# Second attention of an attention sandwich: register-path additions and copies and the projection's bias on Pool and ScalarE instead of VectorE

## Chip, cores and metric

The kernel runs on one core of a Trainium2 chip, in one launch. The metric is the device time of that launch in microseconds, median of three runs.

## What is computed

Two layers work one after the other on x of 8 batches x 512 tokens x 128 features, both with 16 heads of 8 features:

```python
x = x + _layernorm(_L0_attn_ref(_layernorm(x), Wq, bq, Wk, bk, Wv, bv, Wo, bo))   # causal attention
x = x + _layernorm(_L0_ffn_ref(_layernorm(x), g_info, W_qkv, W_proj, b_proj))     # masked attention
```

The second one, with REG = 5 register tokens at the head of each batch:

```python
sim = (qg_n[None, None] * q_n).sum(-1).mean(-1)
sim = (sim - sim.min()) / (sim.max() - sim.min())
pos = sim > 0.9
logits = jnp.einsum('bqhd,bkhd->bhqk', q * scale, k)
def masked_attn(tok_mask):
    key_mask = jnp.concatenate([jnp.ones((Bx, REG), bool), tok_mask], axis=1)
    a = jax.nn.softmax(jnp.where(key_mask[:, None, None, :], logits, -jnp.inf), axis=-1)
    return jnp.einsum('bhqk,bkhd->bqhd', a, v)
x_pos, x_neg = masked_attn(pos), masked_attn(~pos)
reg_out = (x_pos[:, :REG] + x_neg[:, :REG]) * 0.5
tok_out = jnp.where(pos[:, :, None, None], x_pos[:, REG:], x_neg[:, REG:])
return concatenate([reg_out, tok_out]).reshape(Bx, Nx, Cx) @ W_proj + b_proj
```

A token attends to the keys of its own class and to the registers; a register token needs both results, and their mean.

## The kernel before

Five queues (TensorE, VectorE, ScalarE, Pool, SyncE for DMAs) are written out from one list of steps. `phase("p1_", True)` is the causal attention with everything that prepares both attentions; `phase("p2_", False)` the second attention, in the last 400 us. Each engine walks the same list in `part_work` and issues what a step has for it, so the list fixes the order on every queue; semaphores named in `SIGNALS` tie them together, and each engine waits in its own order.

The second attention works through 8 batches of 16 heads, four heads (one quad) at a time: a turn of the loop is two batches, m = 0 to 7 are its quads, and kb = 0 to 3 the blocks of 128 keys, so a turn has 32 slots. In each slot:

- `S`: scores of a later quad (m + 2), queries by keys, in pairs of PSUM banks (`work`, a ring of two pairs, named "pair"; TensorE L682). VectorE takes the negated row maximum (`nm`, L953) and so frees the pair. Pool splits the finished maxima of a quad into three bf16 terms (L1127 to L1137), TensorE transposes them (`mT`, L699), ScalarE copies them (L867), and a DMA puts them into rows of the operand (L1271).
- `ST`: the transposed scores of this quad with the maxima in them (L710), in a ring of three banks (`st`); ScalarE takes the exponential (L853).
- `PV`: values times exponentials, two slots behind (L735), in the bank `pv`, which ScalarE copies to SBUF after a quad (L862). `OT`: transposes back (L753), which VectorE divides by the sum (L959, L963), into `o_turn`.

Between them stand steps of single batches, at slots given by two tables:

```python
def posted(first):
    return [("reg", first), ("oT", first + 1), ("y", first + 2), ("y_stats0", first + 2), ("y_stats1", first + 3),
            ("x_new0", first + 5), ("x_new1", first + 6)]
POST_ODD = posted(3)
POST_EVEN = posted(19)
NEG_EVEN = [("n_add", 9), ("n_max", 10), ("n_exp", 11), ("n_eT", 12), ("n_o", 13), ("n_sum", 14)]
```

`NEG_ODD` is the same from slot 25. The `NEG` steps are the register path: for the five register queries of all heads (80 rows) `n_add` adds the other class's mask (`pen`) to the stored scores (`sx_all`) into `ext` (L972), `n_max` reduces (L980, L982), `n_exp` takes the exponential on ScalarE (L910), `n_eT` transposes on TensorE (L805), copies to `eT` (L986) and inverts the sum (L987), `n_o` multiplies by the values (L815) and scales (L992), and `n_sum` sums over heads (L822) into `o_neg` (L998). The posted steps finish a batch one batch later: `reg` adds `o_neg` to the first five rows of `o_turn` and halves them (L1005, L1007), `oT` transposes `o_turn` (L763, copy L873), `y` is the projection (L770) and its bias (L1011, into `y_sb`), then come the statistics of the layernorm (L926, L930, L933), Pool's power (L1100), the scaling (`x_new0`, `x_new1`, Pool L1159), the residual addition (Pool L1163) and the store (L1277). In the last batch the scaling and the residual addition are VectorE's (L1028, L1032). A bank of `st` is given back to TensorE by the semaphore that `BANK_READ` names for the step.

Of the kernel before, what the change touches and what calls it, by code (L numbers as in the profile page):

```python
# [19 lines left out]
ALU = mybir.AluOpType  # L20
# [3 lines left out]
B, S, D, H, HD = 8, 512, 128, 16, 8  # L24
REG = 5
NB = S // 128
# [74 lines left out]
def posted(first):  # L101
# [27 lines left out]
           "qbd_ready sx_psum sx_read sim_pool sim_dve post_psum post_read y_psum y_read x_done reg_step out_done "  # L129
# [132 lines left out]
def counts(step, causal):  # L262
# [11 lines left out]
    if k.startswith("split"):  # L274
# [33 lines left out]
        "y": {"y_psum": 1, "y_read": 1},  # L308
# [7 lines left out]
def ring_of(step, causal):  # L316

    if causal:
        return "st" if step.kind == "ST" else "work"
    return "pair" if step.kind == "S" else "st"  # L320

# [6 lines left out]
class Part:  # L328
# [24 lines left out]
    def last_reads(self):  # L353

        reads = {}
        for step, banks in zip(self.steps, self.banks):
            for k, w in enumerate(banks):
                name = BANK_READ[step.kind]
# [20 lines left out]
def build(nc, x, near, rows, tri, far, reg_tables, out):  # L379
    with ExitStack() as ctx:  # L380
# [129 lines left out]
        def apart(eng):  # L510

            eng.sem_inc(held, 1)
# [104 lines left out]
        def phase(tag, causal):  # L617
# [27 lines left out]
            with nc.Block() as block:  # L645
                @block.tensor
                def _(pe):
                    def part_work(part):
# [7 lines left out]
                        def take(step, k):  # L656
# [5 lines left out]
                            name = BANK_READ[step.kind]  # L662
# [168 lines left out]
                def _(act):  # L831
# [8 lines left out]
                    def part_work(part):  # L840
                        up, thru = part.upto, part.through
                        late = None
                        for step in part.steps:
# [63 lines left out]
                            elif kind == "n_exp":  # L907
# [3 lines left out]
                                                     ).then_inc(g["n_exp"], 1)  # L911
                            elif kind == "sx":
# [8 lines left out]
                def _(dve):  # L921
# [13 lines left out]
                    def part_work(part):  # L935
                        up, thru = part.upto, part.through
                        for step in part.steps:
# [28 lines left out]
                            elif kind == "n_add":  # L966

                                par = step.batch % 2
                                dve.wait_ge(g["qk_late%d" % par], up("qk_late%d" % par, step))
                                dve.wait_ge(g["n_eT_psum"], up("n_eT_psum", step))  # L970
                                apart(dve)
                                nc.vector.tensor_tensor(ext[:], sx_all[:, batch, :], pen[:, par, :], ALU.add  # L972
                                                        ).then_inc(g["n_step"], 1)
# [9 lines left out]
                            elif kind == "n_eT":  # L983
                                dve.wait_ge(g["n_eT_psum"], thru("n_eT_psum", step))
                                dve.wait_ge(g["n_o_psum"], up("n_o_psum", step))
                                nc.vector.tensor_copy(eT[:], misc[:, banks[0], 0:NB * XQ]).then_inc(g["n_eT_read"], 1)  # L986
# [8 lines left out]
                            elif kind == "n_sum":  # L995
                                dve.wait_ge(g["reg_step"], up("reg_step", step))
                                dve.wait_ge(g["n_sum_psum"], thru("n_sum_psum", step))
                                nc.vector.tensor_copy(o_neg[:, step.batch % 2, :], misc[0:REG, banks[0], 0:D]  # L998
# [328 lines left out]
```

## Time and profile before

| | |
|---|---|
| time, median of 3 runs | 967.97 us (966.99 to 970.48) |
| the profiled execution: its own time | 965.21 us |
| its span, first to last instruction | 963.5 us |
| mean granted TensorE clock | 0.922 |
| busy: TensorE, VectorE, ScalarE, Pool | 791.0, 720.5, 597.4, 321.9 us |
| second attention | about 563 us to the end of the span |

A TensorE operation counts as busy while it runs in a pipeline with others, so its share overstates it. The granted clock is the share of full speed; 1.00 is 2.4 GHz and 0.50 is 1.2 GHz. "Idle before" is the time that an engine waited ahead of an instruction, with the operation that ended the wait. The chain that ended last goes back from the last instruction, at each step to what released it; it tells which engine's delay would be a delay of the end.

### The profile page before, as it was taken

The page shows a single profiled execution, that of the slowest core. Times are in us where ns is not written, and L with a number is a line of the kernel's source. Part 1 is how long each engine was busy: PE and PEld are TensorE (multiplying, and loading weights), DVE is VectorE, ACT ScalarE, POOL GpSimd, SP SyncE. Part 2 cuts the span into 40 slices and gives each one's busy share as a digit, 9 for nine tenths or more (in the row PEclk, how much of TensorE's full clock was granted, in tenths as well). Part 3 has the DMA queues.
Part 4 walks back from the last instruction along what each step waited for, and adds up shares of the span by engine and source line. Part 5 has one row for each costly group of instructions (what it writes and reads, how often), then busy time and mean ns, then how long its engine had stood idle before and what let it go on. Part 6 is the DMA issues. An engine that isn't in the chain of part 4 may idle for free. (4 is left out here: it accounts for less than half of the span.)

```text
span 963.5 us, 19820 instructions
## 1 busy us (share of the span) xinstructions
PE 791.0 (82%) x6789; PEld 355.5 (37%) x6789; DVE 720.5 (75%) x1374; ACT 597.4 (62%) x1161; POOL 321.9 (33%) x623
## 2 busy tenths in 40 slices
PE   1088998888988888899853369989999999999994
PEld 0044554544544454445322013333333333333332
DVE  4165778796878869586636669898899999999952
ACT  1125776666666666657542048877787878787882
POOL 3233545555445545445334010131213131313120
PEclk9568999899999999999896559999999999999997
DMA  4433312524224252401024130303030303020000
GB/s 130 107 83 75 96 45 63 133 65 113 63 58 115 60 130 68 114 22 48 21 67 110 33 73 2 74 14 75 13 74 14 74 14 74 13 75 13 3 14 12
DMA packets 52000, 58.97 MB, mean 61 GB/s; under 512 B 9062, under 2 KB 43830, under 8 KB 51894
## 3 DMA queue, kind: packets, MB, share of 16 engines
q1 hardware_dynamic: 51420, 57.31, 24.0%
q8 instruction: 55, 0.90, 0.4%
q14 instruction: 45, 0.37, 0.1%
q10 hardware_dynamic: 480, 0.39, 0.1%
HBM read 29.48 MB, written 27.30 MB: 59 GB/s over the span
## 5 line engine op out<-in xcount | busy, mean ns | idle before, releaser
L953 DVE TENSOR_REDUCE nm<-work 128x2 f32<-128x1024 f32 (+4 forms) x608 | 505.2, 878 | 97.2 <-PE work L691 61.1
L853 ACT ACTIVATE E<-st 128x512 f32<-128x512 f32 (+1 forms) x864 | 445.0, 584 | 154.8 <-PE st L710 77.9
L735 PE MATMUL pv<-E,vpad 128*32 128x256 f32 x2048 | 165.5, 396 | 1.9 <-ACT E L853 0.6
L689 PE MATMUL work<-kk,qpad 98*128 98x256 bf16 (+3 forms) x512 | 141.4, 315 | 25.7 <-DMA kk<-k_scr 15.5
L682 PE MATMUL work<-kk,qpad 50*128 50x512 bf16 x512 | 119.0, 408 | 27.0 <-DVE nm L953 19.5
L716 PE MATMUL st<-qpad,kk 101*128 101x256 bf16 (+3 forms) x512 | 122.4, 313 | 22.2 <-DMA qpad<-mT 12.9
L1112 POOL TENSOR_SCALAR_AFFINE_SELECT E<-E 128x512 f32<-128x512 f32 x128 | 81.6, 638 | 155.4 <-ACT E L853 154.9
L710 PE MATMUL st<-qpad,kk 53*128 53x512 bf16 x512 | 127.8, 391 | 3.7 <-ACT E L853 1.5
L744 PE MATMUL pv<-E,vpad 128*32 128x512 f32 (+3 forms) x1024 | 98.7, 458 | 9.7 <-POOL E L1112 5.8
L691 PE MATMUL work<-tri_sb,id 128*128 128x128 bf16 x512 | 100.2, 226 | 0.0
L1127 POOL CAST nms<-nm 128x16 bf16<-128x16 f32 x64 | 12.8, 201 | 211.6 <-DVE nm L953 211.5
L1100 POOL TENSOR_TENSOR rstd<-rstd,mhalf 128x4 f32<-128x4 f32 x32 | 32.5, 1016 | 141.0 <-DVE rstd L933 140.8
L689 PEld LDWEIGHTS work<-kk,qpad 98*128 98x128 bf16 x512 | 51.3, 101 | 67.9 <-issue 21.1
L735 PEld LDWEIGHTS pv<-E,vpad 128*32 128x32 f32 x2048 | 40.8, 108 | 86.2 <-issue 49.1
L710 PEld LDWEIGHTS st<-qpad,kk 53*128 53x128 bf16 x512 | 40.7, 94 | 69.4 <-issue 18.4
L716 PEld LDWEIGHTS st<-qpad,kk 101*128 101x128 bf16 x512 | 42.3, 101 | 60.0 <-ACT E L853 21.6
L691 PEld LDWEIGHTS work<-tri_sb,id 128*128 128x128 bf16 x512 | 52.1, 102 | 21.6 <-issue 12.8
L682 PEld LDWEIGHTS work<-kk,qpad 50*128 50x128 bf16 x512 | 25.4, 94 | 91.0 <-DVE nm L953 42.4
L777 PE MATMUL work<-near_sb,xn 128*128 128x128 f32 x64 | 11.8, 313 | 46.3 <-DVE xn L1039 39.6
L862 ACT COPY oT<-pv 128x512 f32<-128x512 f32 x64 | 39.0, 609 | 4.1 <-PE pv L735 2.1
L1176 POOL TENSOR_TENSOR parts<-res,parts 128x512 bf16<-128x512 f32 x32 | 36.9, 1156 | 5.2 <-ACT parts L899 5.2
L867 ACT COPY mT<-st 12x512 bf16<-12x512 bf16 x32 | 18.2, 569 | 31.1 <-PE st L699 31.1
(134 smaller groups left out, 860.1 us busy)
## 6 DMA issues: line engine op xcount, KB each, us to landing
q_scr<-parts SPq DMA_DIRECT2D x192, 64.0 KB, 2.1
k_scr<-parts SPq DMA_DIRECT2D x192, 64.0 KB, 2.0
qpad<-q_scr SPq DMA_DIRECT2D x64, 192.0 KB, 4.6
kk<-k_scr SPq DMA_DIRECT2D x16, 384.0 KB, 6.5
kk<-k_scr SPq DMA_DIRECT2D x32, 192.0 KB, 5.7
x_all<-x SPq DMA_DIRECT2D x8, 256.0 KB, 5.7
out<-x_all SPq DMA_DIRECT2D x8, 256.0 KB, 2.3
qpad<-mT SPq DMA_DIRECT2D x64, 6.0 KB
```

What stands on the lines that cost most here:

```text
L682: mm = nc.tensor.matmul(bank[:, k, :], qrow[r:r + MAX_ROW2, par, p, i * 128:(i + 1) * 128], krow[r:r + MAX_ROW2, par, p, :], start=True, s ...
L689: mm = nc.tensor.matmul(o, qpad[0:MAX_ROW, par, c, h, i * 128:(i + 1) * 128], kk[0:MAX_ROW, par, p * S:p * S + keys], start=True, stop=False)
L691: mm = nc.tensor.matmul(o[:, keys - 128:keys], id16[:], tri_sb[:], start=False, stop=True)
L710: nc.tensor.matmul(bank, krow[r:r + ROWS2, par, p, kb * 128:(kb + 1) * 128], qrow[r:r + ROWS2, par, p, :], start=True, stop=True).then_inc ...
L716: mm = nc.tensor.matmul(bank[:, a * queries:(a + 1) * queries], kk[0:ROWS, par, p * S + kb * 128:p * S + (kb + 1) * 128], qpad[0:ROWS, par ...
L735: mm = nc.tensor.matmul(pv[32 * h:32 * h + VW, cut], vpad[:, par, kb, 4 * c + h, :], E[:, kb, h, cut], start=(kb == 0 and step.use == 0), ...
L744: mm = nc.tensor.matmul(pv[32 * h:32 * h + VW, lo:S], vpad[:, par, kb, 4 * c + h, :], E[:, kb, h, 0:S - lo], start=(kb == 0), stop=(kb == ...
L853: nc.scalar.activation(E[:, kb, heads[0]:heads[-1] + 1, 0:queries], src, ACT.Exp, scale=SCALE).then_inc(g["exp_done"], 1)
L862: nc.scalar.copy(oT[:, m % 2, :], pv[:]).then_inc(g["pv_read"], 1)
L953: nc.vector.tensor_reduce(dst, src, AX.X, ALU.max, negate=True).then_inc(g["max_done"], 1)
L1112: nc.gpsimd.affine_select(out=diag, in_=diag, compare_op=ALU.is_ge, fill=0.0, base=0, pattern=[[0, 4], [1, 128]], channel_multiplier=-1).t ...
L1176: nc.gpsimd.tensor_tensor(parts[:, k, 2, :], res[:, k, :], parts[:, k, 0, :], ALU.subtract).then_inc(g[name], 1)
```

## The change

All of it is in the second attention. `n_add` goes from VectorE to Pool. The copies of `n_eT` and `n_sum` go to ScalarE; the reciprocal of `n_eT` stays on VectorE and waits for `n_exp`. `reg` goes to Pool, and `y` is done in two: ScalarE copies the bank to `y_sb` and gives it back by the new semaphore `y_copied`, then Pool adds the bias in place and raises `y_read`. `reg` and `y` move for every batch except the last, whose steps stay on VectorE. The statistics wait for `y_read` as before.

```diff
+def copied_first(step, causal):
+
+    return step.kind == "y" and not causal and step.batch != 1
+
+def bank_read(step, causal):
+
+    return "y_copied" if copied_first(step, causal) else BANK_READ[step.kind]
...
@@ part_work of ScalarE
+                            elif copied_first(step, causal):
+                                act.wait_ge(g["x_done"], up("x_done", step))
+                                act.wait_ge(g["y_psum"], thru("y_psum", step))
+                                nc.scalar.copy(y_sb[:].rearrange("p j d -> p (j d)"), misc[:, banks[0], :]
+                                               ).then_inc(g["y_copied"], 1)
+                            elif kind == "n_eT":
+                                act.wait_ge(g["n_eT_psum"], thru("n_eT_psum", step))
+                                act.wait_ge(g["n_o_psum"], up("n_o_psum", step))
+                                nc.scalar.copy(eT[:], misc[:, banks[0], 0:NB * XQ]).then_inc(g["n_eT_read"], 1)
+                            elif kind == "n_sum":
+                                act.wait_ge(g["reg_step"], up("reg_step", step))
+                                act.wait_ge(g["n_sum_psum"], thru("n_sum_psum", step))
+                                nc.scalar.copy(o_neg[:, step.batch % 2, :], misc[0:REG, banks[0], 0:D]
+                                               ).then_inc(g["n_sum_read"], 1)
...
@@ part_work of VectorE
-                            elif kind == "n_add":
...
-                                nc.vector.tensor_tensor(ext[:], sx_all[:, batch, :], pen[:, par, :], ALU.add
-                                                        ).then_inc(g["n_step"], 1)
...
-                                nc.vector.tensor_copy(eT[:], misc[:, banks[0], 0:NB * XQ]).then_inc(g["n_eT_read"], 1)
+                                dve.wait_ge(g["n_exp"], up("n_exp", step))
                                 nc.vector.reciprocal(xsum[:], xsum[:]).then_inc(g["n_step"], 1)
...
-                            elif kind == "n_sum":
...
-                            elif kind == "reg" and not causal:
+                            elif kind == "reg" and not causal and step.batch == 1:
...
-                            elif kind == "y":
+                            elif kind == "y" and not copied_first(step, causal):
...
@@ part_work of Pool
+                            elif kind == "n_add":
+
+                                par = step.batch % 2
+                                pool.wait_ge(g["qk_late%d" % par], up("qk_late%d" % par, step))
+                                pool.wait_ge(g["n_eT_psum"], up("n_eT_psum", step))
+                                pool.wait_ge(g["n_step"], up("n_step", step))
+                                apart(pool)
+                                nc.gpsimd.tensor_tensor(ext[:], sx_all[:, batch, :], pen[:, par, :], ALU.add
+                                                        ).then_inc(g["n_step"], 1)
+                            elif kind == "reg" and not causal and step.batch != 1:
+
+                                o = o_turn[0:REG, step.batch % 2, 0, :]
+                                pool.wait_ge(g["o_done"], up("o_done", step))
+                                pool.wait_ge(g["n_sum_read"], up("n_sum_read", step))
+                                apart(pool)
+                                nc.gpsimd.tensor_tensor(o, o, o_neg[:, step.batch % 2, :], ALU.add).then_inc(g["reg_step"], 1)
+                                pool.wait_ge(g["reg_step"], up("reg_step", step) + 1)
+                                nc.gpsimd.tensor_scalar(o, o, 0.5, None, ALU.mult).then_inc(g["reg_step"], 1)
+                            elif copied_first(step, causal):
+                                pool.wait_ge(g["y_copied"], thru("y_copied", step))
+                                nc.gpsimd.tensor_tensor(y_sb[:], y_sb[:], post_b[:].unsqueeze(1).to_broadcast([128, NB, D]),
+                                                        ALU.add).then_inc(g["y_read"], 1)
```

VectorE's queue from slot 2 to slot 5 of a middle turn (an odd batch is being finished), before; p2_ names the semaphores of the second attention:

```order
L963 TENSOR_TENSOR o_turn<-st,rec 128x4x32 [waits p2_post_psum,p2_rec_done]
L953 TENSOR_REDUCE nm<-work 128x2 [waits p2_s_ready] x2
L1005 TENSOR_TENSOR o_turn<-o_turn,o_neg 5x128 [waits p2_n_sum_read,p2_o_done]
L1007 TENSOR_SCALAR o_turn<-o_turn 5x128 [waits p2_reg_step]
L953 TENSOR_REDUCE nm<-work 128x2 [waits p2_s_ready,p2_split]
L953 TENSOR_REDUCE nm<-work 128x2 [waits p2_s_ready] x3
L1011 TENSOR_TENSOR y_sb<-st,rows_sb 128x512 [waits p2_y_psum,p2_x_done]
L926 BN_STATS stats<-y_sb 128x6 [waits p2_y_read,p2_xn_ready,p2_dve_step,p2_x_done]
L926 BN_STATS stats<-y_sb 128x6
L930 BN_AGGR mv<-stats 128x2 [waits p2_dve_step]
```

and in the changed kernel:

```order
L987 TENSOR_TENSOR o_turn<-st,rec 128x4x32 [waits p2_post_psum,p2_rec_done]
L977 TENSOR_REDUCE nm<-work 128x2 [waits p2_s_ready] x2
L977 TENSOR_REDUCE nm<-work 128x2 [waits p2_s_ready,p2_split]
L977 TENSOR_REDUCE nm<-work 128x2 [waits p2_s_ready] x3
L950 BN_STATS stats<-y_sb 128x6 [waits p2_y_read,p2_xn_ready,p2_dve_step,p2_x_done]
L950 BN_STATS stats<-y_sb 128x6
L954 BN_AGGR mv<-stats 128x2 [waits p2_dve_step]
```

The two steps on `o_turn` and the addition into `y_sb` are gone; the statistics stand directly behind the maxima, with the same wait for `y_read`.

Pool's queue at the same place, before (the last split ahead of the projection, then the power):

```order
L1127 CAST nms<-nm 128x8x2 [waits p2_max_done,p2_mT_psum]
L1129 TENSOR_TENSOR nmr<-nm,nms 128x16 [waits p2_split_step]
L1132 CAST nms<-nmr 128x8x2 [waits p2_split_step]
L1134 TENSOR_TENSOR nmr<-nmr,nms 128x16 [waits p2_split_step]
L1137 CAST nms<-nmr 128x8x2 [waits p2_split_step]
L1100 TENSOR_TENSOR rstd<-rstd,mhalf 128x4 [waits p2_dve_step]
L1127 CAST nms<-nm 128x8x2 [waits p2_max_done,p2_mT_psum]
```

and in the changed kernel:

```order
L1136 CAST nms<-nm 128x8x2 [waits p2_max_done,p2_mT_psum]
L1138 TENSOR_TENSOR nmr<-nm,nms 128x16 [waits p2_split_step]
L1141 CAST nms<-nmr 128x8x2 [waits p2_split_step]
L1143 TENSOR_TENSOR nmr<-nmr,nms 128x16 [waits p2_split_step]
L1146 CAST nms<-nmr 128x8x2 [waits p2_split_step]
L1172 TENSOR_TENSOR o_turn<-o_turn,o_neg 5x128 [waits p2_o_done,p2_n_sum_read]
L1174 TENSOR_SCALAR o_turn<-o_turn 5x128 [waits p2_reg_step]
L1177 TENSOR_TENSOR y_sb<-y_sb,rows_sb 128x512 [waits p2_y_copied]
L1109 TENSOR_TENSOR rstd<-rstd,mhalf 128x4 [waits p2_dve_step]
```

The two steps on `o_turn` and the bias follow the five steps of the split and stand ahead of the power.

Pool's queue from slot 8 to slot 9 of a middle turn (the odd batch's scaling and residual addition, and an even batch's masked scores), before:

```order
L1159 TENSOR_SCALAR y_sb<-y_sb,mv,rstd 128x128 [waits p2_pow_done,p2_dve_step,p2_y_read]
L1159 TENSOR_SCALAR y_sb<-y_sb,mv,rstd 128x128
L1159 TENSOR_SCALAR y_sb<-y_sb,mv,rstd 128x128 [waits p2_pow_done,p2_dve_step,p2_y_read]
L1159 TENSOR_SCALAR y_sb<-y_sb,mv,rstd 128x128
L1163 TENSOR_TENSOR x_all<-x_all,y_sb 128x512 [waits p2_dve_step]
L1127 CAST nms<-nm 128x8x2 [waits p2_max_done,p2_mT_psum]
```

and in the changed kernel:

```order
L1190 TENSOR_SCALAR y_sb<-y_sb,mv,rstd 128x128 [waits p2_pow_done,p2_dve_step,p2_y_read]
L1190 TENSOR_SCALAR y_sb<-y_sb,mv,rstd 128x128
L1190 TENSOR_SCALAR y_sb<-y_sb,mv,rstd 128x128 [waits p2_pow_done,p2_dve_step,p2_y_read]
L1190 TENSOR_SCALAR y_sb<-y_sb,mv,rstd 128x128
L1194 TENSOR_TENSOR x_all<-x_all,y_sb 128x512 [waits p2_dve_step]
L1164 TENSOR_TENSOR ext<-sx_all,pen 80x512 [waits p2_n_step,p2_qk_late0,p2_n_eT_psum]
L1136 CAST nms<-nm 128x8x2 [waits p2_max_done,p2_mT_psum]
```

The addition into `ext` stands behind the residual addition here. From slot 24 to 25, where an even batch is finished and an odd one is masked, it stands between the two pairs of scaling steps.

## Rows read from the trace of the kernel before

**Rows 1.** Busy time by engine in one stretch of the second attention (us).

```profile
core 0: us, PE busy (x) PEld busy (x) DVE busy (x) ACT busy (x) POOL busy (x), PEclk, DMA share, GB/s
757.00:804.00 47.00, 44.46 (x434) 16.12 (x430) 42.54 (x57) 37.45 (x75) 10.71 (x27) 1.00 0.20 45
```

**Rows 2.** Chain that ended last, 757 to 805: start us, us, what.

```profile
775.25 1.10 PE st L770 x8
776.45 0.70 DVE y_sb L1011
792.24 0.68 DVE xm L980
```

**Rows 3.** VectorE in order of time, 757 to 805 (idle before in brackets).

```profile
777.41 0.49 DVE L926 BATCH_NORM_STATS2 stats<-y_sb 128x6 f32<-128x128 f32 x2 [0.27 <-DVE y_sb L1011]
788.89 0.68 DVE L972 TENSOR_TENSOR ext<-sx_all,pen 80x512 f32<-80x512 f32 x1
```

**Rows 4.** TensorE in order of time, 757 to 805.

```profile
771.71 0.66 PE L763 MATMUL st<-near_sb,o_turn 128*128 128x128 f32 x4
783.47 0.39 PE L682 MATMUL work<-kk,qpad 50*128 50x512 bf16 x2 [1.43 <-DVE nm L953]
794.29 0.39 PE L682 MATMUL work<-kk,qpad 50*128 50x512 bf16 x2 [0.39 <-DVE nm L953]
```

**Rows 5.** ScalarE in order of time, 757 to 805.

```profile
776.97 2.07 ACT L853 ACTIVATE E<-st 128x512 f32<-128x512 f32 x4 [1.01 <-PE st L710]
```

**Rows 6.** Pool in order of time, 757 to 805.

```profile
771.49 0.20 POOL L1137 CAST nms<-nmr 128x16 bf16<-128x16 f32 x1 [0.17 <-POOL nmr L1134]
786.25 1.58 POOL L1159 TENSOR_SCALAR y_sb<-y_sb,mv,rstd 128x128 f32<-128x128 f32 x2
788.06 2.09 POOL L1159 TENSOR_SCALAR y_sb<-y_sb,mv,rstd 128x128 f32<-128x128 f32 x2 [0.23 <-POOL y_sb L1159]
790.24 1.28 POOL L1163 TENSOR_TENSOR x_all<-x_all,y_sb 128x512 f32<-128x512 f32 x1
```

**Rows 7.** Pool's groups over the whole program: busy us, mean ns of one.

```profile
L1173 POOL TENSOR_TENSOR res<-kf,parts 128x512 f32<-128x512 f32 x16 | 18.5, 1154 | 0.0
L1182 POOL TENSOR_TENSOR prod<-qtok,rows_sb 128x512 f32<-128x512 f32 x8 | 10.7, 1334 | 7.0 <-ACT qtok L906 7.0
L1197 POOL TENSOR_TENSOR rows_sb<-rows_sb,g_n 128x128 f32<-128x128 f32 x1 | 0.4, 406 | 0.1
```

**Rows 8.** ScalarE's copy of 128x512 from PSUM, 563 to 945.

```profile
L873 ACT COPY oT<-st 128x512 f32<-128x512 f32 x7 | 4.1, 585 | 2.7 <-PE st L763 2.7
```

**Rows 9.** VectorE in order of time, 615 to 710.

```profile
627.85 0.69 DVE L1011 TENSOR_TENSOR y_sb<-st,rows_sb 128x512 f32<-128x512 f32 x1 [0.25 <-PE st L770]
641.54 1.52 DVE L972 TENSOR_TENSOR ext<-sx_all,pen 80x512 f32<-80x512 f32 x1
645.73 0.67 DVE L980 TENSOR_REDUCE xm<-ext 80x1 f32<-80x512 f32 x1
```

**Rows 10.** Pool in order of time, 615 to 710.

```profile
622.05 0.20 POOL L1137 CAST nms<-nmr 128x16 bf16<-128x16 f32 x1 [0.17 <-POOL nmr L1134]
641.24 1.28 POOL L1163 TENSOR_TENSOR x_all<-x_all,y_sb 128x512 f32<-128x512 f32 x1
```

**Rows 11.** TensorE in order of time, from three stretches between 586 and 700.

```profile
596.95 0.39 PE L682 MATMUL work<-kk,qpad 50*128 50x512 bf16 x2 [0.34 <-DVE nm L953]
...
623.12 0.66 PE L763 MATMUL st<-near_sb,o_turn 128*128 128x128 f32 x4
...
647.78 0.39 PE L682 MATMUL work<-kk,qpad 50*128 50x512 bf16 x2 [0.93 <-DVE nm L953]
...
698.60 0.39 PE L682 MATMUL work<-kk,qpad 50*128 50x512 bf16 x2 [0.83 <-DVE nm L953]
```

**Rows 12.** Granted TensorE clock (ninth number) in stretches after the wait.

```profile
634.00:639.00 5.00, 4.05 (x28) 0.92 (x28) 4.29 (x4) 2.17 (x4) 3.10 (x8) 0.66 0.00 0
734.00:739.00 5.00, 3.81 (x40) 1.33 (x40) 5.00 (x5) 3.48 (x7) 3.08 (x8) 1.00 0.00 0
```

More of the change, by code:

```diff
@@ L128 @@
            "dve_step pow_done xn_ready xT_psum xT_ready qk_psum qk_read tok_psum tok_read part_done0 part_done1 stored0 stored1 "
-           "qbd_ready sx_psum sx_read sim_pool sim_dve post_psum post_read y_psum y_read x_done reg_step out_done "
+           "qbd_ready sx_psum sx_read sim_pool sim_dve post_psum post_read y_psum y_copied y_read x_done reg_step out_done "
            "n_step n_exp n_eT_psum n_eT_read n_o_psum n_o_read n_sum_psum n_sum_read").split()
@@ L307, in counts @@
         "oT": {"post_psum": 1, "post_read": 1},
-        "y": {"y_psum": 1, "y_read": 1},
+        "y": {"y_psum": 1, "y_read": 1, "y_copied": int(copied_first(step, causal))},
         "y_stats0": {"dve_step": NB},
@@ L357, in last_reads @@
             for k, w in enumerate(banks):
-                name = BANK_READ[step.kind]
+                name = bank_read(step, self.causal)
                 reads[ring_of(step, self.causal), w] = (name, self.total[name] - (self.before[step.n][name] + k + 1))
@@ L661, in take @@
                                 pe.wait_ge(*read)
-                            name = BANK_READ[step.kind]
+                            name = bank_read(step, causal)
                             holder[ring, w] = [(g[name], up(name, step) + k + 1)]
@@ L965, in part_work @@
                                                         ALU.mult).then_inc(g["o_done"], 1)
-                            elif kind == "n_add":
[L968 to L971, printed above, removed]
-                                nc.vector.tensor_tensor(ext[:], sx_all[:, batch, :], pen[:, par, :], ALU.add
-                                                        ).then_inc(g["n_step"], 1)
                             elif kind == "n_max":
@@ L983, in part_work @@
                             elif kind == "n_eT":
-                                dve.wait_ge(g["n_eT_psum"], thru("n_eT_psum", step))
-                                dve.wait_ge(g["n_o_psum"], up("n_o_psum", step))
-                                nc.vector.tensor_copy(eT[:], misc[:, banks[0], 0:NB * XQ]).then_inc(g["n_eT_read"], 1)
+                                dve.wait_ge(g["n_exp"], up("n_exp", step))
                                 nc.vector.reciprocal(xsum[:], xsum[:]).then_inc(g["n_step"], 1)
@@ L994, in part_work @@
                                                                ).then_inc(g["n_o_read"], 1)
-                            elif kind == "n_sum":
-                                dve.wait_ge(g["reg_step"], up("reg_step", step))
-                                dve.wait_ge(g["n_sum_psum"], thru("n_sum_psum", step))
-                                nc.vector.tensor_copy(o_neg[:, step.batch % 2, :], misc[0:REG, banks[0], 0:D]
-                                                      ).then_inc(g["n_sum_read"], 1)
-                            elif kind == "reg" and not causal:
+                            elif kind == "reg" and not causal and step.batch == 1:
                                 o = o_turn[0:REG, step.batch % 2, 0, :]
```

## Prediction

> **What bounds the kernel now.** I read first the busy times of one stretch of the second attention [rows 1]: of 47.00 us TensorE is busy 44.46, VectorE 42.54, ScalarE 37.45 and Pool 10.71. No engine alone sets the time. TensorE and VectorE take turns, and Pool has room, so what counts is which of them is late at which place. The chain that ended last says so [rows 2]: in each batch it runs on TensorE up to the projection of the batch before (it ends at 775.25 + 1.10 = 776.35), then crosses to VectorE for the bias addition (776.45, 0.70 us), stays on VectorE through the statistics, the maxima and the reduction of the register path (792.24), and goes back to TensorE at 794.29 [rows 4]. So there are two segments: about 18 us bound by VectorE, and the rest of a batch bound by TensorE; a batch takes 47.9 us, (794.29 - 698.60) / 2, and 50.8 in the first three [rows 4, 11]. What leaves VectorE in the TensorE segment is worth nothing; what is put between the projection and the statistics is paid in full.
>
> **The register path's copies (eT, o_neg): nothing.** All 8 batches lose a 128x320 copy and a 5x128 copy on VectorE, but both stand in the TensorE segment. On ScalarE they fall into idle time of about a microsecond ahead of a block of exponentials, as the 1.01 us before 776.97 [rows 5]. Cover gone, they would cost at most the 0.585 us of a full 128x512 copy there [rows 8]. The reciprocal that stays behind only waits for an exponential that is long done.
>
> **The bias (y), 7 of the 8 batches: 7 x 1.33 = +9.3 us.** VectorE loses the addition (0.70), but its next instruction is the statistics of the same tile, in the same place of its queue, and behind that stand two maxima that TensorE needs to free its banks. Before: from the start of the addition at 776.45 to the statistics at 777.41 [rows 2, 3], 0.96 us. After: ScalarE has been idle since 775.96 [rows 5], so its copy starts where the addition did, 0.585 us [rows 8]; a handover of 0.10 (as 776.35 to 776.45); Pool's addition with a broadcast operand, 1.334 us, the row of the same shape and broadcast [rows 7]; and 0.27 until the statistics start [rows 3]. That is 2.29 us, so 1.33 more. Bounds: 0.78 with 1.154 for the addition [rows 7] and 0.10 for the last wait, and 1.5 with slower handovers. VectorE sits idle meanwhile, TensorE gets two pairs of banks ahead and then stops. Nothing absorbs this: TensorE already waits 1.43 us for VectorE a little later [rows 4], so VectorE sets the pace and passes its delay on.
>
> **The register rows (reg), 7 batches: +6.0 us.** VectorE did the addition and the halving in 0.5 us, directly behind its last maximum, while TensorE was still busy. Pool has its five split steps first; the last ends at 771.49 + 0.20 = 771.69 [rows 6]. Then come 0.08 to start, an addition of 128 elements per lane (0.41, the 128x128 row [rows 7]), 0.17 between dependent steps [rows 6], the halving (no row has it; I take 0.40 as for the addition, bounds 0.20 from a cast of 16 elements and 0.79, half of the 1.58 us of two scaled 128x128 steps [rows 6]) and a handover of 0.10: 772.85. TensorE started the transposes that read these rows at 771.71, straight out of other work [rows 4]. It now stands 1.1 us, in the segment that it bounds. This gap of 0.02 to 0.03 us between the split's end and the transposes is the same in 5 of the 7 batches; in the first two TensorE comes 0.87 us after the split [rows 10, 11], and loses 0.25. So 5 x 1.1 + 2 x 0.25 = 6.0. With both steps at 0.20 it is 3.7, with a halving of 0.79 it is 8.8.
>
> **The masked sums (ext), 8 batches: -2.7 us.** This addition does lie in the VectorE segment, and takes 0.68 us, 1.52 where Pool's own addition runs beside it [rows 3, 9, 10]. But TensorE works almost without a gap through that part, so it can regain only its wait at the segment's end: 0.34, 0.93 and 0.83 us in the first three batches [rows 11], 0.39 in the next four [rows 4]; the last batch has no maxima behind it. That sums to 3.66. On Pool the addition comes before the second half of the scaling in odd batches, but behind the scaling and the residual addition in even ones. There the residual addition starts at 790.24 now [rows 6]; without VectorE's addition beside it the scaling's second pair takes 1.58 instead of 2.09, so it starts at 789.7, ends at 791.0, and the masked sum (1.154 [rows 7]) is there at 792.3, against the reduction's 792.24 [rows 2], which otherwise could have moved up. The two late even batches so lose their 0.39 and 0.1 besides: 3.66 - 0.98 = 2.7.
>
> The 2.09 against 1.58 us of Pool is what this trace shows of the two engines in each other's way. The Trainium skill, GPSIMD Engine Reference, section Key points, says that Pool shares its SBUF interfaces with VectorE and contends with VectorE instructions in a 2-port mode or with two SBUF inputs. By that rule the masked sum on VectorE was such a one and the contention leaves with it, as I reckoned; if the 2.09 had another cause, two even batches would lose 0.5 us each more.
>
> **The clock: +1.3 us.** In two of the seven segments the granted clock fell to the lower level (mean 0.66 against 1.00) just after TensorE's wait for VectorE [rows 12]. Price: from the bias addition to the reduction 645.73 - 627.85 = 17.88 us in such a segment [rows 9], 792.24 - 776.45 = 15.79 in another [rows 2]; of the 2.09 us between them 0.84 is the slower masked sum, so 1.25. With a second wait of 1.3 us shortly before the old one I expect one segment more of this kind; bounds are both gone (-2.5) and all seven (+6.3).
>
> **Sum:** 9.3 + 6.0 - 2.7 + 1.3 = +13.9 us. The profiled execution took 965.2 us (span 963.5), so 979.1; it lies 2.8 us under the median of the runs, so 981.9, and I say **982**. All terms at their low ends give 5.5 + 3.7 - 3.7 - 2.5 = +3.0 (971); at their high ends 10.5 + 8.8 - 0 + 6.3 = +25.6 (994).
>
> **Rivals.**
> *VectorE's relief decides (faster).* About 2.6 us per batch leave VectorE, which has only some 4 us of idle time in a batch [rows 1]. If TensorE could run far enough ahead over the wait at the statistics, it would regain its waits for VectorE, 1.43 + 0.39 = 1.8 us in each of seven batches [rows 4]: -12.7 us, 955. It decides from the point at which TensorE has more than 2.3 us of maxima stored. Against it: the banks hold two pairs, and VectorE's maxima in the queue stand behind the statistics. For it: that busy share. 0.07.
> *Pool is quick (same).* Every term near its low end, above all small 5x128 steps and fast handovers: about +3, 971. The means of Pool's rows are steady, which speaks against it. 0.12.
> *The clock goes down everywhere (slower still).* With waits of 1.1, 1.3 and 1.4 us in a batch, all or nearly all segments run at the lower level: 13.9 + 5 = +19 us, or 987 in the terms of the median, more if the halving is long. For it: two segments do so already after 1.3 to 1.5 us of waiting. Against it: others with 1.43 us didn't. 0.18.
> *The change does not do what it says:* excluded in part by the listed order, where the instructions stand on the other queues and the statistics still wait for the addition.
>
> **How the numbers follow.** My forecast has 0.63, the slower rival 0.18, the two others 0.12 and 0.07. The range is 971 to 992: from the low ends to the clock rival with a long halving. A measurement here can tell about 0.5%, 4.8 us, from no change: slower by more 0.81, within it 0.12, faster by more 0.07.
>
> **What would show it.** Right: in each middle batch VectorE idle for about 2.2 us with Pool's y_sb addition named as what ended it; TensorE's transposes of o_turn waiting about 1.1 us for Pool; a Pool addition of 1.3 us for y_sb and 1.15 for ext; ScalarE's copies without effect on the exponentials; a batch of about 50 us in place of 47.9. Wrong: statistics that start within 0.5 us of where they did, a segment under 15 us, or TensorE's wait of 1.43 us gone.

## The result, and the profile after

The changed kernel takes 981.52 us (median of 4 runs, 979.46 to 983.58), the kernel before 967.92 (4 runs, 966.99 to 970.48): ratio 1.0164, 95% interval 1.0127 to 1.0200. The forecast was 982, within 971 to 992. The profiled execution took 982.71 us (span 981.0), at a mean granted clock of 0.920.

The chain that ended last, in the stretch that answers to [rows 2] (start us, us, what):

```profile
778.10 0.63 PE st L773 x4
...
781.61 1.10 PE st L780 x8
782.79 0.60 ACT y_sb L925
783.46 1.28 POOL y_sb L1177
785.88 1.02 issue
```

From TensorE it now goes over ScalarE and Pool, where it was one step of 0.70 us on VectorE. The first line, the transposes of `o_turn`, follows a wait of TensorE. TensorE in order of time, the lines with a wait of one batch (idle before in brackets):

```profile
778.10 0.63 PE L773 MATMUL st<-near_sb,o_turn 128*128 128x128 f32 x4 [1.11 <-POOL o_turn L1174]
...
787.04 0.39 PE L692 MATMUL work<-kk,qpad 50*128 50x512 bf16 x2 [1.30 <-DVE nm L977]
...
790.92 0.39 PE L692 MATMUL work<-kk,qpad 50*128 50x512 bf16 x2 [1.29 <-DVE nm L977]
...
801.79 0.39 PE L692 MATMUL work<-kk,qpad 50*128 50x512 bf16 x2 [0.45 <-DVE nm L977]
```

Before, this list had two lines in a batch, 1.43 and 0.39 us [rows 4]. The first two of the four are new. VectorE in order of time:

```profile
785.00 0.49 DVE L950 BATCH_NORM_STATS2 stats<-y_sb 128x6 f32<-128x128 f32 x2 [2.44 <-POOL y_sb L1177]
...
799.74 0.68 DVE L996 TENSOR_REDUCE xm<-ext 80x1 f32<-80x512 f32 x1
```

The projection ends at 781.61 + 1.10 = 782.71, so the statistics start 2.29 us behind it; before it was 777.41 - 776.35 = 1.06 [rows 2, 3]. ScalarE in order of time:

```profile
782.79 0.59 ACT L925 COPY y_sb<-st 128x512 f32<-128x512 f32 x1 [0.47 <-PE st L780]
...
804.57 0.42 ACT L930 COPY eT<-st 128x320 f32<-128x320 f32 x1
```

and Pool in order of time:

```profile
776.71 0.20 POOL L1146 CAST nms<-nmr 128x16 bf16<-128x16 f32 x1 [0.17 <-POOL nmr L1143]
776.89 0.44 POOL L1172 TENSOR_TENSOR o_turn<-o_turn,o_neg 5x128 f32<-5x128 f32 x1
777.42 0.53 POOL L1174 TENSOR_SCALAR o_turn<-o_turn 5x128 f32<-5x128 f32 x1
783.46 1.27 POOL L1177 TENSOR_TENSOR y_sb<-y_sb,rows_sb 128x512 f32<-128x512 f32 x1 [5.50 <-ACT y_sb L925]
...
795.52 1.57 POOL L1190 TENSOR_SCALAR y_sb<-y_sb,mv,rstd 128x128 f32<-128x128 f32 x2 [0.23 <-POOL y_sb L1190]
797.18 1.28 POOL L1194 TENSOR_TENSOR x_all<-x_all,y_sb 128x512 f32<-128x512 f32 x1
798.41 1.16 POOL L1164 TENSOR_TENSOR ext<-sx_all,pen 80x512 f32<-80x512 f32 x1
```

The reader sees the predicted order: split, two small steps on the register rows, then the bias as soon as ScalarE has copied. Pool had been idle for 5.50 us ahead of the bias: it isn't overloaded, it is slow at one place where VectorE stands behind it. How often this happens, by the waits of the second attention, 563 to 963 (engine, line, waited for: us in total, times, longest):

```profile
PE work L692 <- DVE nm L977: 20.3, 23, 1.3
DVE stats L950 <- POOL y_sb L1177: 17.1, 7, 2.4
PE st L773 <- POOL o_turn L1174: 5.3, 5, 1.1
```

The granted clock (ninth number) in three stretches behind the waits:

```profile
735.00:745.00 10.00, 9.16 (x74) 2.26 (x72) 8.28 (x14) 6.01 (x12) 5.96 (x11) 0.66 0.00 0
837.00:847.00 10.00, 9.21 (x72) 2.03 (x69) 8.30 (x14) 5.58 (x11) 5.51 (x10) 0.66 0.00 1
889.00:899.00 10.00, 8.31 (x72) 2.13 (x73) 8.85 (x15) 5.73 (x11) 4.57 (x10) 0.83 0.01 2
```

0.66 of full speed over 10 us is 6.8 us at 1.2 GHz in place of 2.4 GHz, 0.83 is 3.4 us. Together that is all but 0.1 of the 17.1 us at the lower level between the first and the last register reduction. Before, two segments had 3.4 us each, 0.66 over 5 us [rows 12].

**Where the 15.5 us come from.** I measure from the start of the first register reduction (`xm`, 594.9 us before and 596.9 now) to the end of the span: 368.6 us before, 384.1 now. The other 2.0 us of the profiled difference lie ahead of it, in code that wasn't touched. TensorE's waits, summed over the rows of each kind:

| | before | after | difference |
|---|---|---|---|
| behind the bias (new, 7 x 1.30) | 0 | 9.1 | +9.1 |
| for Pool's register rows (1.14, 0.90, 1.11, 1.10, 1.10) | 0 | 5.3 | +5.3 |
| the older wait in the VectorE segment | 8.1 | 6.6 | -1.5 |
| the wait at that segment's end | 3.7 | 2.6 | -1.1 |
| for DMAs of maxima | 1.3 | 1.5 | +0.2 |
| low clock, 2 and 5 times 3.4 us, at 1.25 each | 2.5 | 6.3 | +3.8 |

The sum is +15.8, against 15.5. The waits are read from the rows; the clock's line is an estimate, at the prediction's price. Another estimate comes from the batches, counted from one `xm` to the next: less all of TensorE's waits, a batch takes 45.3 to 46.2 us where the clock stays up, and 47.6 to 48.5 where it falls (the seventh, shorter by its place, is left aside). The excess of the low batches over the mean of the others is 4.4 us before and 7.0 after, so +2.6.

The gain at the older wait isn't independent of the clock. That wait is shorter than 1.2 us in two batches only:

```profile
738.32 0.61 PE L692 MATMUL work<-kk,qpad 50*128 50x512 bf16 x2 [0.74 <-DVE nm L977]
840.76 0.61 PE L692 MATMUL work<-kk,qpad 50*128 50x512 bf16 x2 [0.69 <-DVE nm L977]
```

These are the two batches that stay low for 6.8 us, and the operation itself takes 0.61 for 0.39 us. They hold 1.15 of the 1.5 us. In the experiments below it is the same: the older wait is 0.76 and 0.83 us in reg_back and 0.67 in only_y, each time in a batch with a spell (a stretch at the lower clock) of 6.8 us, and 1.27 to 1.5 in every other batch of the kernels with the old table. A slower TensorE comes later to its wait, so what it seems to gain there is part of what the clock costs.

### The profile page after: what moved, and what is told of

Same layout as the page of the kernel before. It is cut to its first block and busy times, and to the rows that moved or that the text cites. A ratio compares the mean times of both kernels' runs of the same rounds, so it can differ in the third digit from the quotient of the medians.

```text
span 981.0 us, 19837 instructions
## 1 busy us (share of the span) xinstructions
PE 796.0 (81%) x6789; PEld 355.6 (36%) x6789; DVE 704.8 (72%) x1329; ACT 606.6 (62%) x1184; POOL 344.8 (35%) x652
## 5 line engine op out<-in xcount | busy, mean ns | idle before, releaser
L701 PEld LDWEIGHTS work<-tri_sb,id 128*128 128x128 bf16 x512 | 52.0, 101 | 22.0 <-issue 13.7
L787 PE MATMUL work<-near_sb,xn 128*128 128x128 f32 x64 | 11.8, 313 | 45.2 <-DVE xn L1048 39.0
```

The lines of the kernel that those rows point to most:

```text
L701: mm = nc.tensor.matmul(o[:, keys - 128:keys], id16[:], tri_sb[:], start=False, stop=True)
```

## Experiments

The stretch from the first `xm` to the span's end is called the tail below. In the profiles it tells steps apart that the totals can't: those of the kernel before spread by 1.4 to 2.3% over the 22 or 23 runs on each of these chips. Much of that spread lies ahead of the tail: the first `xm` starts at 588.6 to 603.2 us in the 13 profiles, behind code that the edits hardly touch. "Low clock" is twice the shortfall of the granted clock, summed over stretches of 2 us from the first `xm` to the last.

| kernel | tail | low clock | median of runs | ratio to before on the same chip |
|---|---|---|---|---|
| before | 368.6 | 6.9 | 967.92 | 1 |
| after | 384.1 | 17.1 | 981.52 | 1.0164 [1.0127, 1.0200] |
| y_back | 376.8 | 13.7 | 977.34 | 1.0115 [1.0032, 1.0199] |
| reg_back | 379.6 | 17.1 | 980.57 | 1.0183 [1.0099, 1.0266] |
| y_reg_back | 368.0 | 6.8 | 966.86 | 1.0002 [0.9961, 1.0043] |
| only_y | 376.5 | 10.3 | 978.90 | 1.0166 [1.0116, 1.0216] |
| stats_later | 369.6 | 0.0 | 970.17 | 1.0036 [0.9990, 1.0082] |
| reg_late_y | 364.2 | 0.0 | 961.53 | 0.9970 [0.9944, 0.9997] |
| base_later | 364.8 | 0.0 | 961.38 | 0.9956 [0.9921, 0.9990] |
| all_later | 355.9 | 0.0 | 954.90 | 0.9901 [0.9863, 0.9939] |
| base_all_later | 360.4 | 0.0 | 959.68 | 0.9940 [0.9898, 0.9982] |
| later_y_back | 354.9 | 0.0 | 957.03 | 0.9921 [0.9889, 0.9953] |
| later_add_back | 359.9 | 0.0 | 957.06 | 0.9907 [0.9869, 0.9945] |

Each tail is that of one execution, and how much the tail of one kernel varies from execution to execution wasn't measured. Beyond 1 us tail and total agree on which kernels are slower than before and which faster, but not everywhere on the size: only_y is 7.9 us over before in the tail and 16 by its ratio, later_y_back 13.7 under it and 8, and in both the tail's figure lies outside the interval. So differences of a few us between two tails are readings of two traces, and those under about 1 us are not to be leaned on.

The theory: two handovers to a slower engine stand where TensorE or VectorE waits in order, the bias ahead of the statistics and the register rows ahead of their transposes. The rivals: Pool and VectorE hinder each other, ScalarE's new copies delay the exponentials, or the clock alone does it.

### y_back: the bias alone goes back to VectorE

```diff
 def copied_first(step, causal):
-    return step.kind == "y" and not causal and step.batch != 1
+    return False
```

> The changed kernel with the bias addition on VectorE again in all batches; reg, ext and the two copies stay moved. Theory (two places: a wait for Pool's bias ahead of the statistics, some 1.25 us in each of 7 batches, and a wait of TensorE for Pool's register rows, 1.1 us in 5 batches and less in 2): the first is gone, the second stays, so about 8 to 10 us faster than the changed kernel and 3 to 6 us slower than before, 972 us; VectorE's idle time ahead of the statistics back at 0.27 us, TensorE's transposes of o_turn still waiting 1.1 us. Rival (the moved work costs all over, by contention between Pool and VectorE or by ScalarE's extra copies ahead of its exponentials): one operation back of five per batch returns about a fifth of the loss, 979 us.

Measured: a tail of 376.8, 7.3 us less than after, where I expected 8 to 10. VectorE in order of time:

```profile
786.42 0.69 DVE L1020 TENSOR_TENSOR y_sb<-st,rows_sb 128x512 f32<-128x512 f32 x1 [0.25 <-PE st L780]
787.38 0.49 DVE L950 BATCH_NORM_STATS2 stats<-y_sb 128x6 f32<-128x128 f32 x2 [0.27 <-DVE y_sb L1020]
```

The 2.44 us are gone and 0.27 are left, as before the change. TensorE's waits for Pool's register rows stay: 0.85, 0.63, 0.63, 0.88, 1.10, 1.10, together 5.2. The low clock fell only from 17.1 to 13.7. The totals of this chip are wide, 968.4 to 981.7 in four runs. Their median, 977.34, lies nearer to the rival's 979 than to my 972. So the waits in the trace speak against the rival here, and the totals don't.

### reg_back: the register rows alone go back

```diff
@@ part_work of VectorE
-                            elif kind == "reg" and not causal and step.batch == 1:
+                            elif kind == "reg" and not causal:
@@ part_work of Pool
-                            elif kind == "reg" and not causal and step.batch != 1:
...
```

> The changed kernel with the two steps on the register rows on VectorE again; bias, ext and copies stay moved. Theory: TensorE's waits for Pool at the transposes of o_turn are gone (5.3 us in the changed kernel's trace), the wait for the bias stays, so 5 to 6 us faster than the changed kernel, 976 us, about 8 us slower than before. Rival (spread cost): the two steps are the smallest of the moved ones, so nearly nothing comes back, 981 us.

Measured: a tail of 379.6, 4.5 us less than after, about the 5.3 us of waits that vanish. VectorE's wait for the bias stays (17.0 us in 7), and the low clock too (17.1), though one of its spells follows another wait: 1.49 us for a DMA, in a batch of 53.7 us. The total doesn't show the gain: 980.57 is what the rival said (981), and its interval is 1.7% wide.

### y_reg_back: both go back; the masked sums and the two copies stay moved

Both edits above together.

> Bias and register rows back on VectorE; only ext on Pool and the copies eT and o_neg on ScalarE stay moved. Theory: the loss is gone, and what ext is worth shows: TensorE's waits at the end of the VectorE segment fall from 3.66 to about 2.6 us, so 1 us faster than before, 967 us (965 to 968.5); with the 2.7 us of the prediction 965. Rival (ScalarE's copies and the Pool traffic cost): slower than before by some us, 971 or more.

Measured: a tail of 368.0 and a total equal to before's within 0.4%. So the whole loss is in the two steps; the masked sums and ScalarE's copies of `eT` and `o_neg` together change nothing that the total shows. The two undone alone give back 7.3 + 4.5 = 11.8, together 16.1. The other 4.3 come where both are gone: two spells of 3.4 us at the low clock fewer than the single undoings predict (17.1, 13.7, 17.1 and 6.8 us in the four kernels), 2.5 us at 1.25 each. TensorE's waits for VectorE, from the first `xm` on, sum to 18.3 us in after, 10.6 in y_back and 10.5 here, and don't show the other 1.8. The batches less their waits do: by that measure the low clock costs 7.0 us in after, 7.5 in y_back (four spells of 3.4 us, each in a batch of its own), 6.3 in reg_back and 2.8 here. The single undoings together gain 0.2 us of it, both at once 4.2, which is about the 4.3. Why the clock falls less often here is open. The same kernel answers to the term of the masked sums. TensorE's waits for VectorE, by the waits from 563 to 963:

```profile
PE work L692 <- DVE nm L977: 12.5, 16, 1.5
```

From the first `xm` on they are 10.5 us against 11.8 before. Those at the segment's end are 0.34, 0.34, 0.42, 0.34, 0.43, 0.34, 0.34: 2.55 where it was 3.66.

### only_y: the bias moves, masked sums and register rows stay on VectorE

```diff
@@ part_work of VectorE (reg as in reg_back)
+                            elif kind == "n_add":
+                                dve.wait_ge(g["n_eT_psum"], up("n_eT_psum", step))
+                                nc.vector.tensor_tensor(ext[:], sx_all[:, batch, :], pen[:, par, :], ALU.add
+                                                        ).then_inc(g["n_step"], 1)
...
```

> Only the bias moved (copy on ScalarE, addition on Pool), together with the two small copies; register steps and ext on VectorE. Theory: two waits of 1.3 us of TensorE per batch again, 7 to 9 us over the kernel before: 376 to 378 us from the first xm to the end, 977 in all, near the variant in which only the register steps were put back (379.6). Rival (the loss needs ext on Pool or its queue): under 373.

Measured: a tail of 376.5, 7.9 us more than before, as expected. The ratio of 1.0166 stands for 16 us; the profiled execution was the fastest of the four (975.50 to 985.15), and what the others lost besides is not known. Pool's scaling, its group from 563 to 945 in this kernel (busy us, mean ns of one, idle before it):

```profile
L1180 POOL TENSOR_SCALAR y_sb<-y_sb,mv,rstd 128x128 f32<-128x128 f32 x28 | 23.9, 864 | 2.5 <-POOL y_sb L1180 1.6 <-issue 0.4
```

and in y_reg_back, where the masked sums are on Pool:

```profile
L1181 POOL TENSOR_SCALAR y_sb<-y_sb,mv,rstd 128x128 f32<-128x128 f32 x28 | 22.0, 793 | 1.2 <-POOL y_sb L1181 0.7
```

The scaling is slower, by 1.9 us in all, where VectorE's addition of two tiles runs beside it; before the change that addition was slowed too, 1.52 for 0.68 us [rows 3, 9]. The change takes both away, and y_reg_back, which has this part of it, equals before. Contention at this place is no cause of the loss. Contention of the bias itself is not tested here; stats_later, next, keeps every move, the bias too.

### stats_later: the statistics one slot later, all moves kept

If the price is a wait in the queue, more work between bias and statistics must hide it. Only the second attention's table changes:

```diff
+def posted_far(first):
+    return [("reg", first + 0), ("oT", first + 1), ("y", first + 2), ("y_stats0", first + 3), ("y_stats1", first + 4),
+            ("x_new0", first + 5), ("x_new1", first + 6)]
...
-                others += work_of(POST_ODD, -1, True, slot) + (work_of(PREP2_ODD, -1, True, slot) if causal else [])
+                others += work_of(POST_ODD if causal else posted_far(3), -1, True, slot) + (work_of(PREP2_ODD, -1, True, slot) if causal else [])
```

and the same for `POST_EVEN` with 19.

> The changed kernel, all five operations moved, but in the second attention the two statistics steps stand one slot later in the table (+3 and +4 for +2 and +3). Theory: Pool's bias is ready when VectorE comes to the statistics, so the wait of 2.4 us is gone without undoing the move; the 5.3 us of the register rows stay. About 972 us (968 to 974). If VectorE's relief of 0.7 us per batch counts in its segment, below 970. Rival (the move costs by contention or by load on Pool, not by the place where VectorE waits): no gain, 980 us.

Measured: a tail of 369.6, 14.5 us less than after. VectorE waits for Pool's bias nowhere, and the clock is 1.00 throughout. TensorE's waits for VectorE fall from 18.3 to 11.8 us, 6.5 of the 14.5; five spells of the low clock are gone too, 6.3 us at 1.25 each. So about half of the gain is waiting, and most of the rest clock. With ten runs and a ratio of 1.0036 the total agrees: all the moved work still stands on the slower engines, and nearly all of the loss is gone, so neither Pool's load nor contention made it. The register rows' wait stays, by the waits from 563 to 963:

```profile
PE st L778 <- POOL o_turn L1179: 5.4, 6, 1.1
```

### reg_late_y and base_later: the same table without the register rows' move, and without any move

reg_late_y is reg_back with `posted_far`; base_later is the kernel before with it.

> As with the statistics one slot later, and the register steps back on VectorE. Theory: the 5.4 us of TensorE's waits for Pool go, so 364 to 365 us from the first xm to the end and 965 us in all, if VectorE does not pay for its 0.5 us per batch in the TensorE segment. Rival: VectorE is so near its limit that the 0.5 us come back as longer waits for it: 367 and more.

> The kernel before, nothing moved, only the statistics one slot later. It tells whether the place of the statistics alone gives what the changed kernel got back. Theory: here nobody waits for the bias, the same VectorE work is only spread, so TensorE's wait for VectorE of 1.3 us becomes two of together about 1.3 us; 0 to 2 us faster than before from a clock that falls less often: 366.5 to 368.5 us from the first xm. Rival (bunched statistics were the whole cost): 364 or less.

Measured: tails of 364.2 and 364.8. The two differ by the bias, the masked sums and the copies, so with this table these moves are worth nothing that the totals show (0.9970 and 0.9956). Against stats_later, reg_late_y is 5.4 us shorter, which is the size of the register rows' wait. And base_later is 3.8 us shorter than the kernel before, where I expected at most 2.1; its two spells of the low clock are gone, 2.5 us at 1.25 each, and TensorE waits 11.0 us for VectorE instead of 11.8. So the kernel before already lost something with a bias directly ahead of its statistics, most of it by the clock.

### all_later: every posted step with a slot of distance

```diff
-    return [("reg", first + 0), ("oT", first + 1), ("y", first + 2), ("y_stats0", first + 3), ("y_stats1", first + 4),
-            ("x_new0", first + 5), ("x_new1", first + 6)]
+    return [("reg", first + 0), ("oT", first + 2), ("y", first + 3), ("y_stats0", first + 4), ("y_stats1", first + 5),
+            ("x_new0", first + 6), ("x_new1", first + 7)]
```

> The changed kernel with all five operations moved, and in the second attention the table of a finished batch stretched: reg stays, the transposes oT and the projection y one slot later (+2, +3), the statistics at +4 and +5, the scaling at +6 and +7. Theory: both waits go, that for the bias as with the statistics alone one slot later, and TensorE's 5.4 us for the register rows too, since the transposes now come 2 us after Pool's steps. So from the first reduction xm to the end 364 to 366 us, against 368.6 before and 369.6 with the statistics alone later; about 965 us. Rival (the transposes bind TensorE for another reason, or Pool's load delays the next split): the 5 us stay, 970.

Measured: a tail of 355.9, and 954.90 us (950.21 to 960.68), 0.9901 [0.9863, 0.9939]: faster than both kernels, by 9 us more than I expected. Pool in order of time:

```profile
761.11 0.53 POOL L1179 TENSOR_SCALAR o_turn<-o_turn 5x128 f32<-5x128 f32 x1
768.60 1.27 POOL L1182 TENSOR_TENSOR y_sb<-y_sb,rows_sb 128x512 f32<-128x512 f32 x1 [6.96 <-ACT y_sb L930]
```

TensorE and VectorE, whose lines wait for nothing here:

```profile
763.06 0.66 PE L778 MATMUL st<-near_sb,o_turn 128*128 128x128 f32 x4
```

```profile
770.64 0.47 DVE L955 BATCH_NORM_STATS2 stats<-y_sb 128x6 f32<-128x128 f32 x2
```

The rows are there at 761.64 and read at 763.06; the bias ends at 769.87 and the statistics start at 770.64. The operations on Pool last as long as in after. Only their distance to the reader has changed. TensorE's waits for VectorE in the second attention:

```profile
PE work L697 <- DVE nm L982: 8.5, 19, 0.7
```

Against stats_later the tail is 13.7 us shorter. 5.4 of it are the register rows, 3.3 the waits for VectorE (11.8 to 8.5, from the first `xm` on). The other 5 us are for the most part no waits. From the second `xm` to the seventh, first stats_later, then all_later:

```profile
643.74:888.24 244.50, 227.95 (x2219) 82.19 (x2218) 210.26 (x267) 196.55 (x391) 67.60 (x156) 1.00 0.19 43
638.72:873.13 234.41, 224.26 (x2214) 82.87 (x2211) 209.00 (x267) 196.26 (x390) 67.67 (x156) 1.00 0.20 45
```

TensorE is busy 3.7 us less over the same work, at the same clock. Why stays open.

### base_all_later, later_y_back, later_add_back: what the moves are worth with this table

The kernel before with the table of all_later; all_later with the bias back on VectorE; all_later with the masked sums back.

> The kernel before, nothing moved, with the same stretched table as the version that was 12.7 us faster in the second attention (355.9 us from the first xm to the end). It tells how much of that is the table alone. Theory: with nobody waiting for Pool the moved work is worth what it takes from VectorE in its segment (bias and masked sums, some 1.3 us per batch), so 363 to 366 us here, about as with only the statistics later (364.8). Rival (the table is all of it, the moves give nothing): 356 to 358.

> The stretched table with four of the moves, the bias on VectorE. Theory: the bias costs VectorE 0.7 us in its segment in 7 batches, so 359 to 361 us from the first xm to the end, 3 to 5 over the version with all moves. Rival (the moves give nothing once nobody waits): 356.

> The stretched table with four of the moves, ext on VectorE again. Theory: 0.6 to 0.7 us in 7 batches come back unless TensorE's latency from the transposes over rec, o_turn and xm binds there (a wait of about 0.4 stayed in every version), so 357 to 361 us. Rival: nothing, 356, as ext was worth only 1 us in the changed kernel.

Measured: tails of 360.4, 354.9 and 359.9, against 355.9 of all_later. For base_all_later I expected 363 to 366, so the table alone gives more than I thought. The moves are worth 4.5 us here, and the masked sums alone bring 4.0 of them. The bias brings nothing: back on VectorE the tail is even 1.0 shorter, where I expected 3 to 5 longer, so nothing shows that the 0.70 us which leave VectorE between the two segments are missed. TensorE's wait at the segment's end, in later_add_back:

```profile
685.33 0.39 PE L697 MATMUL work<-kk,qpad 50*128 50x512 bf16 x2 [0.95 <-DVE nm L982]
```

and in all_later:

```profile
687.46 0.39 PE L697 MATMUL work<-kk,qpad 50*128 50x512 bf16 x2 [0.43 <-DVE nm L982]
```

This pair repeats in six batches of the two kernels, 6 x 0.52 = 3.1 of the 4.0 us. In the totals the four kernels can't be told apart (0.9901 to 0.9940, with intervals that overlap). That the stretched table beats the kernel before is shown by the totals; that the moves add to it is shown by the traces alone.

## Why the prediction was right, and where a term was not

- **Which wait ends last.** Right. The step "what is put between the projection and the statistics is paid in full" is what the trace shows, and y_reg_back and stats_later give the same from two sides.
- **The bias.** Predicted +9.3 us, 1.33 each with an addition of 1.334. The addition took 1.269, the statistics start 1.23 later than before, and TensorE stands 1.30 in each of 7 batches: 9.1. Undoing it gave 7.3, with most of the low clock still there. The low bound was added up wrongly: 0.585 + 0.10 + 1.154 + 0.10 - 0.96 is 0.98 and not 0.78, so 6.9 us for 5.5, and +4.4 for +3.0 in all, 972 for 971.
- **The register rows.** Predicted +6.0, with 1.1 us in five batches and 0.25 in two. The small steps took 0.44 and 0.53 where I took 0.41 and 0.40. TensorE's wait was 0.90 to 1.14 in five batches, 5.3 together. Which five was different: in the other two a DMA's wait of 0.85 and 0.62 us stands shortly ahead, so that TensorE comes late anyway. Undoing it gave 4.5, and with the longer table 5.4.
- **The masked sums.** This term was mis-sized: predicted -2.7, measured -1.1. The addition took 1.157 us on Pool, as taken, and the scaling's second pair took 1.57 in place of 2.09. What failed is the step that TensorE can regain its whole wait at the segment's end, less 0.98. That wait has a floor of 0.34: it is 0.34 in the first batch even before the change [rows 11], and at this place no kernel here has less. The end of the segment holds a chain of short steps that can't start earlier (transposes, reciprocal, division, the two steps on `xm`, one maximum); that this chain makes the floor is argued from the order of the rows, not tested. The seven waits could have given 3.66 - 7 x 0.34 = 1.3 at most. A reader finds it by asking what the smallest wait of a group is, before the sum of the group is counted as gain.
- **The older wait.** I expected 1.43 to stay; it went from 8.1 to 6.6 us in all, a gain of 1.5 that the sum lacked and that about makes up for the masked sums. Most of it (1.15) stands in the two batches with the long spells of the low clock, so it belongs to the next term.
- **The clock.** Predicted one more low segment, +1.3. There were three low segments for two, but two of them stayed low for 6.8 us where each had 3.4 before. At 1.25 us for each 3.4 that is +3.8, less the 1.15 that the older wait gives up; the batches less their waits give +2.6. The length of a spell wasn't thought of. The price comes out of the batches as 1.3 (reg_back) to 2.2 us (before) for each 3.4, so 1.25 was at the low end.
- **The copies.** Right at nothing. They took 0.42 and 0.25 us, and y_reg_back, which has them and the masked sums, equals before. No run has the copies alone.
- **Pool and VectorE in each other's way.** The scaling's second pair went from 2.09 [rows 6] to 1.57 us once the masked sum had left VectorE, and its mean from 864 to 793 ns between only_y and y_reg_back. The Trainium skill, GPSIMD Engine Reference, section Key points, says that Pool contends with VectorE instructions of two SBUF inputs; by that rule this is what should happen, and the trace agrees. It speaks for the change, and decides little.
- **The pace.** "50.8 in the first three" batches counts three rows, which bound only two; after the change the middle batches took 50.5 to 51.9 us, where about 50 was forecast.
- **The rivals.** VectorE's relief (955) didn't come: 1.30 us of new waiting in every batch. Quick Pool (971) neither. The clock rival was the nearest wrong one: part of it happened.

The forecast was +13.9 us. The medians differ by 13.6 (981.52 - 967.92), the two profiled executions by 17.5, of which 2.0 lie in untouched code. In the terms the sum was 15.8 rather than 13.9: the masked sums gave 1.6 less and the clock cost 2.5 more than forecast, while the older wait (-1.5) and the register rows (-0.7) came out cheaper. So the total came out nearer than its terms did, and that is in part luck: a floor that the prediction overlooked was made up for by a gain that it had no term for.

## What to carry to other kernels

Here an operation that went to an idle but slower engine cost its added latency wherever a busy engine stood in order behind it; ask how many slots lie between the result and its reader before asking which engine has room. One slot of distance for each handover was worth more (384.1 to 355.9 us in the tail) than the whole choice of engines (360.4 to 355.9), and only with it did the moves turn from a loss into a gain, as far as the traces tell. Where a group of waits is to shrink, count from its smallest member, not from zero.

## What the runs showed of the hardware

- On Pool, five partitions cost as much as 128. Ahead of the transposes a 5x128 addition took 0.44 us and the multiplication by a constant 0.53, against 0.41 for a 128x128 addition [rows 7]. A 128x512 addition with a broadcast operand took 1.27, and the residual addition without one 1.28.
- The granted clock fell to the lower level behind waits of 1.3 us, in stretches of 10 us of which TensorE was busy 8.3 to 9.2. A spell lasted 3.4 us or twice that, and didn't follow every pair of such waits. In the seven kernels with a stretched table TensorE's waits for VectorE are under 1 us but for one of 1.2 in two of them, and between the first and the last `xm` the clock never fell. A wait of 1.49 us for a DMA had a spell behind it in reg_back, one of 1.31 in all_later had none. Why it falls in one batch and not in the next is open.
- So a wait of TensorE can cost more than itself: y_back and reg_back gave back 11.8 us, both together 16.1, and by the estimates above 2.5 to 4.0 of the difference is the clock.
